# Attention loops of a graph network in another order of work: product of maxima first, sums and queries alternating, maxima in two parts

### What is the reference?

```python
# graph transformer, two layers
a = (kw * q_i).sum(-1) * pri[:, etype].T / SQRT_D
amax = segment_max(a, dst)
ex = exp(a - amax[dst]);  den = segment_sum(ex, dst)
agg = segment_sum(ex / (den[dst] + 1e-16) * m, dst)
...
# GAT, two layers
e = leaky_relu(s_src[src] + s_dst[dst], 0.2)
m = segment_max(e, dst);  w = exp(e - m[dst])
out = segment_sum(w / segment_sum(w, dst)[dst] * h[src], dst)
```

### Which lines change?

`tops` and `top3` are the maxima's way back to the edges, `tails` and `tail3` their way to the nodes. Maxima are split in two bf16 parts instead of three, and ScalarE's two activations get a bias of one each, so that the exponent is the smaller of the difference and 1 rather than of the difference and 0. The lags of the later steps grow by one position. On TensorE `tops` comes first in each position, then one sum and one query product in turn, and the maxima's own steps come last. On VectorE the maxima's steps take other places.

```diff
-    SUBTRACT, WEIGH, ADD = 7, 8, 9
-    PEAK, SCATTER = 8, 10
-    KEEP, EXP = 3, 10
-    AGAIN = 6
+    SUBTRACT, WEIGH, ADD = 8, 9, 10
+    PEAK, SCATTER = 9, 11
+    KEEP, EXP = 3, 11
+    AGAIN = 7
...
# TensorE; query and scatter now do one tile u of a position
                 def position(r, b, q):
                     if q == 0:
                         load_round(pe, q_regs, r, 0)
-                        scatter(*back(r, b, q, SCATTER))
-                        query(r, q)
-                        tops(*back(r, b, q, PEAK))
+                    tops(*back(r, b, q, PEAK))
+                    for u in range(GRP):
+                        scatter(*back(r, b, q, SCATTER), u)
+                        query(r, q, u)
                     if q == 1:
-                        scatter(*back(r, b, q, SCATTER))
-                        tops(*back(r, b, q, PEAK))
                         to_rows(r - 1, 1 - b)
-                        query(r, q)
                     if q == 2:
-                        tops(*back(r, b, q, PEAK))
-                        query(r, q)
                         to_columns(r - 1)
-                        scatter(*back(r, b, q, SCATTER))
                     if q == 3:
                         to_nodes(r - 1, 1 - b)
-                        tops(*back(r, b, q, PEAK))
-                        query(r, q)
-                        scatter(*back(r, b, q, SCATTER))
...
# ScalarE: weights(), and position()
-                        act.activation(below[:, q, :], diff[:, q, :], ACT.Relu, scale=-1.0).then_inc(s_below, 1)
+                        act.activation(below[:, q, :], diff[:, q, :], ACT.Relu, bias=k.ones[:, 0:1],
+                                       scale=-1.0).then_inc(s_below, 1)
...
+                    if q == 2:
+                        factors(r - 2)
                     if q == 3:
                         fresh(r, b)
-                        factors(r - 2)
...
# VectorE: scored()
+                        if not (isinstance(r, int) and r < 2):
+                            dve.wait_ge(s_diff[q], r)
...
# VectorE: tails() (split() is cut in the same way)
                         if step == 1:
+                            c.settle()
                             c.mark(dve.tensor_copy(high, tail[:, :, :]))
                         if step == 2:
-                            c.mark(dve.tensor_tensor(tail[:, :, :], tail[:, :, :], high, ALU.subtract))
-                        if step == 3:
-                            c.mark(dve.tensor_copy(mid, tail[:, :, :]))
-                        if step == 4:
-                            c.mark(dve.tensor_tensor(tail[:, :, :], tail[:, :, :], mid, ALU.subtract))
-                        if step == 5:
-                            dve.tensor_copy(low, tail[:, :, :]).then_inc(s_tail, 1)
+                            c.settle()
+                            dve.tensor_tensor(low, tail[:, :, :], high, ALU.subtract).then_inc(s_tail, 1)
...
# VectorE: the new order
                     late, other = r - 1, 1 - b
+                    summed(rs, qs)
+                    if q == 3:
+                        moved(late, other, 5)
+                    multiplied(r, q)
+                    if q == 3:
+                        moved(late, other, 6)
+                        split(late, other, 0)
+                    subtract(rs, bs, qs)
+                    if q == 3:
+                        split(late, other, 1)
+                    add(ra, qa, 0)
+                    weigh(*back(r, b, q, WEIGH))
+                    if q == 2:
+                        moved(late, other, 0)
+                    add(ra, qa, 1)
+                    if q == 2:
+                        moved(late, other, 1)
+                    scored(r, b, q)
                     if q == 1:
                         tails(late, 0)
                     if q == 2:
-                        moved(late, other, 0)
-                        moved(late, other, 1)
-                    summed(rs, qs)
+                        moved(late, other, 2)
+                    add(ra, qa, 2)
                     if q == 1:
                         tails(late, 1)
                     if q == 2:
-                        moved(late, other, 2)
-                    multiplied(r, q)
+                        moved(late, other, 3)
+                    add(ra, qa, 3)
+                    if q == 0:
+                        scan(late, other)
                     if q == 1:
                         tails(late, 2)
+                        rescale(r - 2)
+
+                        load_round(dve, add_regs, r, 2 - ADD)
                     if q == 2:
-                        moved(late, other, 3)
...
```

More of the change, by code:

```diff
@@ L845, in attend_rows @@
     SLOTS = TG + 1
-    W3 = 3 * heads
-    MV = W3 + 1
+    W2 = 2 * heads
+    MV = W2 + 1
     lanes = TG * heads
@@ L850, in attend_rows @@
     assert TG * MV <= 512 and P + lanes <= 512 and FW <= 512
-    SUBTRACT, WEIGH, ADD = 7, 8, 9
-    PEAK, SCATTER = 8, 10
-    KEEP, EXP = 3, 10
-    AGAIN = 6
+    SUBTRACT, WEIGH, ADD = 8, 9, 10
+    PEAK, SCATTER = 9, 11
+    KEEP, EXP = 3, 11
+    AGAIN = 7
     EARLY = 4
-    LINKS = 18
+    LINKS = 12
     assert R % 2 == 0
@@ L880, in attend_rows @@
         tail = sb("tail", [P, TG, heads], F32)
-        tail3 = sb("tail3", [P, TG, MV], BF16)
+        tail2 = sb("tail2", [P, TG, MV], BF16)
         gone = sb("gone", [P, TG], F32)
@@ L886, in attend_rows @@
         cuts = sb("cuts", [P, 2, heads * SLOTS + 1], F32)
-        rest = sb("rest", [P, TG, heads], F32)
         gap = sb("gap", [P, heads], F32)
         factor = sb("factor", [P, heads], F32)
-        top3 = sb("top3", [P, 2, TG, W3], BF16)
+        top2 = sb("top2", [P, 2, TG, W2], BF16)
         peak = sb("peak", [P, GRP * heads], F32)
@@ L1007, in weights @@
                         act.activation(wtd[:, q, :, :].rearrange("p g (h c) -> p (g h) c", h=heads)[:, :, hw:HW],
-                                       below[:, q, :].unsqueeze(2), ACT.Exp, scale=-1.0).then_inc(s_exp[q], 1)
+                                       below[:, q, :].unsqueeze(2), ACT.Exp, bias=k.ones[:, 0:1],
+                                       scale=-1.0).then_inc(s_exp[q], 1)
                 def position(r, b, q):
+                    if q == 2:
+                        factors(r - 2)
                     if q == 3:
                         fresh(r, b)
-                        factors(r - 2)
                     indices(r, q)
@@ L1078, in _, with query @@
                 q_regs = tile_registers(pe, TG, f"{name}_q")
-                def query(r, q):
+                def query(r, q, u):
                     if here(r):
[L1082 to L1092, removed]
+                        tile_of, = loaded(pe, q_regs, q * GRP + u, 1)
+                        if u == 0:
+                            pe.wait_ge(s_hot[q], r * 16 + 16)
+                            pe.wait_ge(s_used[(q - 2) % RND], r + (2 if q >= 2 else 1))
+                        for part in range(3):
+                            last = pe.matmul(k.psum[:, Q_BANK + q % 2, u * qw:(u + 1) * qw],
+                                             hot_q[:, q, u * P:(u + 1) * P],
+                                             queries[:, part, ds(tile_of * qw, qw)],
+                                             start=part == 0, stop=part == 2)
+                        if u == GRP - 1:
+                            last.then_inc(s_q[q], 1)
                 def to_rows(r, b):
@@ L1114, in to_nodes @@
                             last = pe.matmul(k.psum[:, MAX_BANK, u * MV:(u + 1) * MV], hot16[:, b, u, :],
-                                             tail3[:, u, :], start=True, stop=True)
+                                             tail2[:, u, :], start=True, stop=True)
                         last.then_inc(s_mv, 1)
@@ L1124, in tops, with scatter @@
                         for u in range(GRP):
-                            last = pe.matmul(k.psum[:, TOP_BANK, u * W3:(u + 1) * W3], hot_p[:, q, u * P:(u + 1) * P],
-                                             top3[:, b, q * GRP + u, :], start=True, stop=True)
+                            last = pe.matmul(k.psum[:, TOP_BANK, u * W2:(u + 1) * W2], hot_p[:, q, u * P:(u + 1) * P],
+                                             top2[:, b, q * GRP + u, :], start=True, stop=True)
                         last.then_inc(s_pk[q], 1)
-                def scatter(r, b, q):
+                def scatter(r, b, q, u):
                     if here(r):
[L1131 to L1136, removed]
+                        if u == 0:
+                            pe.wait_ge(s_wtd[q], r + 3)
+                            pe.wait_ge(s_wide, r + 2)
+                        pe.wait_ge(s_acc[u], r * RND + (q + 1))
+                        pe.matmul(k.psum[:, SUM_BANK + u, 0:FW], hot[:, b, q * GRP + u, :], wtd[:, q, u, :],
+                                  start=True, stop=True).then_inc(s_sum[u], 1)
                 def position(r, b, q):
@@ L1207, in tails @@
```

(31 more changed lines are left out.)

### Where does the old version spend its time?

The page is one execution under the profiler, slowest core; times in us unless marked ns, Lnnn a source line. Parts: engine busy times, 40 slices in busy tenths (PEclk is TensorE's granted clock), DMA queues, the critical chain, the costliest instruction groups (busy, mean ns, idle before and its releaser), DMA issues. The chain is left out here.

```text
span 6105.4 us, 93242 instructions
## 1 busy us (share of the span) xinstructions
PE 4178.6 (68%) x22251; PEld 2689.8 (44%) x22252; DVE 3702.3 (61%) x8334; ACT 1436.4 (24%) x3784; POOL 1744.8 (29%) x1773
## 2 busy tenths in 40 slices
PE   2686788876757776685666648498892777726774
PEld 1344333333335554334555424345551555525663
DVE  8988866654357776535666667502215667754555
ACT  2520000110113331012222123101101444414442
POOL 1410000000037771005666100000001766507772
PEclk7965899988966666896556669799995667765555
DMA  0002101111435551044444239464452555414443
GB/s 4 0 0 105 76 32 54 75 75 60 176 94 175 171 171 32 7 176 144 150 151 151 48 110 324 168 244 163 160 186 68 159 156 156 124 51 125 133 130 70
DMA packets 375020, 710.37 MB, mean 116 GB/s; under 512 B 57484, under 2 KB 281773, under 8 KB 352301
## 3 DMA queue, kind: packets, MB, share of 16 engines
q1 hardware_dynamic: 301613, 516.21, 24.5%
q0 software_dynamic: 73216, 192.01, 12.0%
HBM read 539.62 MB, written 168.40 MB: 116 GB/s over the span
## 5 line engine op out<-in xcount | busy, mean ns | idle before, releaser
L1035 POOL DMA_INDIRECT g_e_got<-relation_table,g_e_idx x832 | 804.7, 967 | 1926.1 <-ACT g_e_idx L958 1712.3
L1035 POOL DMA_INDIRECT ga_e_got<-gat_table,ga_e_idx x416 | 421.5, 1013 | 1487.9 <-ACT ga_e_idx L958 1365.8
L1661 PE MATMUL psum<-adj_hot_s,adj_hot_d 128*128 128x512 f16 (+1 forms) x2912 | 624.0, 378 | 136.7 <-issue 85.3
L1135 PE MATMUL psum<-g_e_wtd,g_e_hot 128*128 128x136 f32 x1664 | 439.7, 426 | 160.1 <-DVE g_e_wtd L1312 135.0
L1661 PEld LDWEIGHTS psum<-adj_hot_s,adj_hot_d 128*128 128x128 f16 x2912 | 277.7, 103 | 483.4 <-issue 160.1
L1035 POOL DMA_INDIRECT gb_e_got<-gat_table,gb_e_idx x416 | 398.8, 959 | 303.8 <-ACT gb_e_idx L958 192.2
L1135 PEld LDWEIGHTS psum<-g_e_wtd,g_e_hot 128*128 128x128 f32 x1664 | 355.1, 292 | 215.9 <-DVE g_acc L1325 175.4
L1644 DVE TENSOR_SCALAR adj_hot_s<-adj_wide,adj_node 128x3200 f16<-128x3200 f16 x416 | 435.6, 1047 | 0.0
L1915 PE MATMUL psum<-ggn_adj_buf,ggn_M 128*128 128x512 f32 (+1 forms) x1050 | 403.7, 547 | 2.5 <-PEq L653 2.5
L1088 PE MATMUL psum<-g_q,g_e_hot_q 128*128 x2496 | 334.4, 287 | 76.9 <-issue 44.1
L1135 PE MATMUL psum<-ga_e_wtd,ga_e_hot 128*128 128x260 f32 x832 | 329.0, 565 | 67.7 <-DVE ga_e_wtd L1312 66.3
(11 more groups left out here) (531 smaller groups left out, 7929.1 us busy)
## 6 DMA issues: line engine op xcount, KB each, us to landing
ggn_adj_buf<-adjacency_t SPq DMA_DIRECT2D x75, 1600.0 KB, 6.8
relation_table<-g_tab_out SPq DMA_DIRECT2D x50, 1024.0 KB, 3.8
adjacency<-adj_cum SPq DMA_DIRECT2D x25, 1600.0 KB, 5.2
g_e_hot_q<-by_dst_gather SPq DMA_DIRECT2D x208, 128.0 KB, 3.0
g_e_hot<-by_dst_scatter SPq DMA_DIRECT2D x52, 512.0 KB
g_e_hot_p<-by_dst_gather SPq DMA_DIRECT2D x208, 128.0 KB, 2.8
nb_cum<-adjacency SPq DMA_DIRECT2D x25, 1024.0 KB, 13.0
adjacency_t<-nb_flip SPq DMA_DIRECT2D x25, 1024.0 KB, 9.7
```

Source lines behind the costliest of these rows:

```text
L1035: pool.indirect_dma_start(got[:, q, u, :], None, table[:, :], bass.IndirectOffsetOnAxis(ap=idx[:, q, u:u + 1], axis=0)).then_inc(s_got[q], 16)
L1135: pe.matmul(k.psum[:, SUM_BANK + u, 0:FW], hot[:, b, q * GRP + u, :], wtd[:, q, u, :], start=True, stop=True).then_inc(s_sum[u], 1)
L1661: last = pe.matmul(k.psum[:, b, 0:n], hot_d[:, q, :], hot_s[:, q, at:at + n], start=False, stop=False, skip_group_check=True)
```

### How long did it take before?

| what | us |
|---|---|
| median of 3 runs (lowest to highest) | 6111.18 (6110.32 to 6116.57) |
| profiled execution, time / span | 6107.36 / 6105.4 |
| TensorE busy (share of span) | 4178.6 (68%) |
| TensorE weight loads | 2689.8 (44%) |
| VectorE busy | 3702.3 (61%) |
| ScalarE busy | 1436.4 (24%) |
| GpSimd busy | 1744.8 (29%) |
| mean granted TensorE clock | 0.737 of full speed |

### What was predicted before the run?

GpSimd's gathers, about 519 us a call, were taken as the floor; gains of 105 us (transformer calls), 40 (third) and 2 (fourth) made 147, taken as 130, giving 5980 us, between 5915 and 6060.

### What happened to the run time?

Faster: a run takes 2.3% less time than it did.

| | before | after |
|---|---|---|
| median of the runs on one chip, us | 6113.88 | 5971.88 (5966.63 to 5973.34, 4 runs) |
| ratio to before | | 0.9765, 95% interval 0.9748 to 0.9782 |
| span of the profiled execution, us | 6105.4 | 5964.8 |

What follows compares the result with a forecast made beforehand.

Steps and rivals of the forecast that it cites:

- The bound: Attention loop's four calls: 416 gathers need about 519 us a call; the calls ran 38, 96, 87 and 5 us above.
- The fourth call: Last attention call, 524.3 us: sits on the gather floor, 5 us above it, and was given 2 us of gain.
- The transformer calls: First two calls: 134 us of excess from engines waiting on each other, about 15 us left each, 105 us gained.
- Product first takes most of that away: Transformer calls: issuing the one-hot product first removes most of VectorE's 190.9 us wait before the maxima's reduction.
- The step to the indices: Calls above the floor: VectorE and TensorE waiting on each other delays use of gathered rows and so the next indices.
- the dropped operations: Six small VectorE operations a round, about 0.25 us each: some 1.5 us a round, 78 us in the transformer calls.
- a danger of this kind: Product to nodes behind all sums and queries, VectorE waiting: 3 us a round gives 6345 us, 1 us 6190; slower 0.08.
- The alternation of sums and queries: TensorE in the third call: alternating sums with queries hides weight loads; half of that call's excess, 40 us.
- The second step of the sum that failed: Third call, bound more by TensorE, sums alone busy 329.0 us: half of its 87 us excess gained, 40 us.
- 17 us for them and new waits together: Whole sum: cut from 147 to 130 us because some gathers stretch to 1.5 or 2 us and new waits appear.

### Why was the prediction right in its total, and what it had wrong?

**The bound, right.** It held that GpSimd's gathers, about 1.25 us each and 519 us a call, are the floor, and that the gain must come from calls above it. After the change gathers run back to back: the two transformer calls take 530.6 and 531.2 us, 416 times the mean of 0.975 us plus 0.30 us, and VectorE waits 233.7 us for gathered rows. The fourth call was to give 2 us and lost 1.5.

**The transformer calls, right in size, in good part by luck.** 105 us were forecast, 109.6 us measured (26.0 and 83.6). The forecast put the whole excess of both calls down to engines waiting on each other. But the second call was 58 us longer than the first, with the same code, because VectorE stood at each of its ten loop turns, waiting for nothing that the profile shows (59.8 us in all, 41.7 of them ahead of the maxima's reduction). The change ended this stall, and so did every other variant with 7710 VectorE instructions instead of 8334. Of the four kernels with the higher number (8334, or 8338 with spare operations) three have it, in one or two of their four calls: the kernel before, the new order with three parts, and the change with the weighting cut in four. The kernel with spare operations has none, so the number of instructions alone doesn't decide it; what VectorE stood for stays open.

**The first step that failed: "Product first takes most of that away", with that wait as a cause of the excess.** The forecast took the 190.9 us that VectorE stood before the maxima's reduction in the two transformer calls as what held gathers back. The wait did fall, to 58.4 us. But with only the maxima in two parts and the old order it was still 165.0 us, and the transformer calls took 534.4 and 534.6 us, less than 4 us each above their final length. In the first of them the wait was not shorter than before (79.1 to 76.4 us), and the call 22 us shorter. The wait was real and nearly free.

**The step to the indices, wrong too.** The forecast said that late use of gathered rows delays the next indices. ScalarE hardly ever waited there: in the second transformer call before, 0.5 us apart from the call's start. Indices were late because, in ScalarE's fixed order, the copy of gathered rows ahead of them waited for VectorE's weighting (79.2 us in that call). The weighting comes at the end of the chain: maxima, product back to the edges, difference, exponent.

**The cause that the runs show in its place.** The main part of the gain comes from two parts instead of three: alone, in the old order, they took the kernel from 6112.99 to 5994.82 us, 118 us. The stall at the loop's turns is 58 of these. The rest is shorter work and an earlier end of the maxima's steps, about half each: in the first transformer call, free of the stall, two parts took 556.6 us to 534.4, and to 545.1 with the six dropped operations of a round put back on spare tiles that nobody waits for. The whole kernel with these spare operations took 6018.25 us. The forecast had 1.5 us a round, 78 us, for the dropped operations in the transformer calls; VectorE's busy time there fell by 67 us with two parts alone (843.2 to 776.4), and putting the operations back cost 21 us of the calls' time.

**The likely link, not shown.** Before, TensorE stood 140.4 us in the transformer calls ahead of the product of the maxima with the nodes' one-hots, for VectorE's last step of cutting the maxima in three parts, with a position's queries and sums behind it. Two parts brought this wait down to 63.0 us. In the first transformer call, free of the stall in every kernel, the wait and the call's length go together: 73.7 us and 556.6 before, 61.1 and 552.4 in the change with TensorE's old order, 30.7 and 534.4 with two parts alone, 12.2 and 533.8 in the new order with three parts, 0.0 and 530.6 after the change. With the spare operations it was 27.9 us in a call of 545.1, so it is not the only term. No run moved that product alone.

**The order of work** was worth 53 us with three parts (6059.8 us) and 23 us more on top of two parts (5994.82 to 5971.88 us), of which the calls show 9 us. With three parts it shortened the two transformer calls by 73 us, where two parts alone gave 102 and both 110: each removes much of the same excess. The GAT calls became 14 and 6 us longer by it. Its halves belong together: with TensorE's order of before and all else of the change, the kernel took 6137.16 us, 24 us more than before and 165 us more than after, and lost it in the GAT calls (668.0 and 550.0 us). The forecast had named a danger of this kind, a product to the nodes that two engines place at different times, but it came with the old TensorE order and not with the new one. The alternation of sums and queries, to which the forecast gave the first GAT call's 40 us, does nothing: with all sums and then all queries the kernel took 5971.28 us. With it the weight loads of that call's sums are busy 35 us less, as forecast, and the call is no shorter for it.

**The second step of the sum that failed: the first GAT call, 40 us forecast, 7.3 us measured.** It was put down to TensorE. In the kernel after its gathers run back to back, but at 1136 ns in the mean instead of 1013 ns, since 93 of the 416 begin during VectorE's weighting of 1.22 us, an instruction with both inputs in SBUF, and end 0.81 to 0.84 us after it. Cut in four, the weighting left the gathers at 963 ns, at most 1.20 us, and the call at 583.1 us instead of 598.3. So the longer gathers are worth 15 us of the 33 that were missing, and behind them stands the wait for VectorE's weighting. Two parts alone had already brought the call to 598.4 us, with gathers of 1008 ns: the new order turned waits for indices into longer gathers and gained nothing there. The Trainium skill, page "SBUF — State Buffer", section "Who interferes with whom", says that a VectorE instruction with two SBUF inputs contends with a GpSimd instruction that reads SBUF. In this kernel a gather's indices lie in SBUF, and this trace agrees, with its 0.8 us of gather left after the weighting's end. The forecast had seen gathers of 2 us in this call and had taken off 17 us for them and new waits together.

**What closed the sum.** The calls gave 115.4 us of the 140.6 us between the spans, and 25.2 us came from outside first and last gathers, where nothing was forecast. They made up for most of what the first GAT call lacked. Of them 12 us lie between the second transformer call and the first GAT call (1303.5 to 1291.5 us), where the code is the same but for the ends of the calls. In the six kernels of the experiments the time outside ran from 3784 to 3817 us against 3778.9 us after. Part of this is no work of any edit: ahead of the first call, where all eight kernels have the same code, 1749.4 to 1762.3 us pass. Why the rest differs is open.

### What carries over to other kernels?

In a software pipeline whose engines keep a fixed order, price a wait by undoing it, not by its length: here 165 us of wait cost next to nothing. Where one call is longer than another with the same code, look for the difference first: here it was an engine that stood once in each turn of the loop, and its end was the largest single part of the gain. Judge an experiment on the calls that are free of it. Follow a late instruction back through its own engine's order, since the wait that delays it can stand at an instruction ahead of it. Move both engines' halves of a hand-over together, and once an engine runs back to back, look at what lengthens its own instructions.

### What did the runs show of the hardware?

An indirect gather of GpSimd for 128 rows takes 0.94 to 0.95 us and leaves 0.30 us before the next, for rows of 516, 1024 and 1040 bytes alike. A gather begun while VectorE multiplies two fp32 tiles of SBUF (0.69 us for 512 elements a partition, 1.22 us for 1024) mostly ends about 0.82 us after that instruction, up to 2.0 us long in all; with pieces of 256 elements the longest was 1.20 us. In the first GAT call this was not random: one gather was hit in each of 93 of the 104 weightings, so that 79 us of the call's 598.3 (416 times 1136 less 946 ns) were such time. The hold-up can also fall on VectorE. In the first GAT call with two parts in the old order, 19 gathers began 0.02 to 0.03 us after a weighting; they took their usual 0.95 us, and the weighting 1.28 instead of 1.22 us, as here:

```profile
4696.40 0.95 POOL L1036 DMA_INDIRECT ga_e_got<-gat_table,ga_e_idx  x1 [0.30 <-issue]
...
4696.38 1.28 DVE L1300 TENSOR_TENSOR ga_e_wtd<-ga_e_msg,ga_e_wtd 128x1024 f32<-128x1024 f32 x1
```
